# Second attention: the products that add the row maxima, split into pairs of 64-row halves

**Trace summary.** How to read it: one execution, slowest core, us unless ns; L and a number is a source line. 1 busy time by engine, 2 the same in 40 slices (tenths; PEclk the granted TensorE clock), 3 DMA queues, 4 the chain that set the end, 5 groups by cost and what they waited for, 6 DMA issues and landing times. The chain is left out here.

```text
span 1046.7 us, 18230 instructions
## 1 busy us (share of the span) xinstructions
PE 988.8 (94%) x6748; PEld 853.7 (82%) x6748; DVE 630.4 (60%) x1102; ACT 501.2 (48%) x968; POOL 355.3 (34%) x244
## 2 busy tenths in 40 slices
PE   4899999999999999999999999999999969999975
PEld 3879989898998989899898989989877757666554
DVE  6566457556646755664675566467448736777464
ACT  4357336535634643563464366346345115556423
POOL 3344324424432442533344153331246203500050
PEclk9989999999999999999999999999999988999987
DMA  6011002001100300110030011000053056430001
GB/s 221 1 62 41 2 1 100 0 0 60 40 0 0 100 0 0 60 40 0 0 100 0 0 60 60 0 0 2 19 194 108 14 167 161 61 61 1 2 0 41
DMA packets 31460, 46.53 MB, mean 44 GB/s; under 512 B 3520, under 2 KB 15424, under 8 KB 31424
## 3 DMA queue, kind: packets, MB, share of 16 engines
q1 hardware_dynamic: 30848, 46.03, 14.8%
q10 hardware_dynamic: 576, 0.00, 0.0%
HBM read 41.83 MB, written 4.19 MB: 44 GB/s over the span
## 5 line engine op out<-in xcount | busy, mean ns | idle before, releaser
L432 DVE TENSOR_TENSOR ptL<-tbank,ptH 128x512 fp32r<-128x512 f32 x192 | 132.1, 688 | 82.7 <-ACT ptH L292 82.5
L292 ACT ACTIVATE ptH<-tbank 128x512 fp32r<-128x512 f32 x192 | 115.6, 602 | 91.2 <-PE tbank L544 90.7
L544 PE MATMUL tbank<-ident,probs 128*128 128x128 f32 x864 | 131.0, 276 | 5.3 <-DVE qTL L434 2.8
L318 ACT ACTIVATE probs<-score,negmax 128x768 f32<-128x768 f32 x128 | 115.5, 903 | 29.7 <-DVE negmax L445 29.7
L445 DVE TENSOR_REDUCE negmax<-score 128x1 f32<-128x768 f32 x128 | 118.8, 948 | 14.6 <-PE score L74 14.6
L72 PE MATMUL obank<-ptH,vH 128*128 128x256 f32 x384 | 121.4, 316 | 0.0
L544 PEld LDWEIGHTS tbank<-ident,probs 128*128 128x128 f32 x864 | 97.8, 140 | 14.5 <-DVE probs L411 3.0
L403 DVE TENSOR_REDUCE sumsq<-probs 128x2 f32<-128x256 f32 (+1 forms) x80 | 42.0, 526 | 112.0 <-ACT probs L287 71.8
L74 PE MATMUL score<-wkvH,kvT_lo 128*128 128x256 f32 x384 | 108.7, 283 | 0.0
L73 PE MATMUL score<-wkvL,kvT_hi 128*128 128x256 f32 x384 | 108.7, 283 | 0.0
L72 PE MATMUL score<-wkvH,kvT_hi 128*128 128x256 f32 x384 | 108.6, 283 | 0.0
(11 more groups left out here) (257 smaller groups left out, 2320.0 us busy)
## 6 DMA issues: line engine op xcount, KB each, us to landing
wqo_stage<-in_wq SPq DMA_DIRECT2D x9, 1024.0 KB, 5.6
wqo_stage<-in_wo SPq DMA_DIRECT2D x8, 1024.0 KB, 5.0
wkv_stage<-in_wkv SPq DMA_DIRECT2D x9, 512.0 KB, 6.4
a_qS<-q_scratch SPq DMA_DIRECT2D x24, 128.0 KB, 4.9
ctx_stage<-in_ctxT SPq DMA_DIRECT2D x2, 1024.0 KB, 12.8
kS<-k_scratch SPq DMA_DIRECT2D x32, 64.0 KB, 3.3
q_scratch<-qpart SPq DMA_DIRECT2D x16, 128.0 KB, 1.9
wqo_stage<-in_down_w SPq DMA_DIRECT2D x3, 512.0 KB, 3.5
```

Source lines behind the costliest of these rows:

```text
L292: act.activation(out, tbank[c % 2][:], ACT.Copy, scale=scale).then_inc(t_hi, 1)
L318: act.activation(probs[:, m % NP, :], score[m % 2][:, 0:SKV], ACT.Exp, bias=negmax[:, m:m + 1], accum_out=rsum[:, m:m + 1]).then_inc(s_exp, 1)
L432: i = dve.tensor_tensor(out, tbank[c % 2][:], f32(hi), ALU.subtract)
L544: i = pe.transpose(tbank[c % 2][:, n * P:(n + 1) * P], block_in, S.ident[:])
```

**Old kernel.**

| | before |
|---|---|
| median of 3 runs (lowest to highest) | 1049.95 us (1046.86 to 1050.12) |
| the profiled execution's own time | 1048.5 us |
| its span | 1046.7 us |
| granted TensorE clock, mean | 0.978 |
| busy: TensorE products, weight loads | 988.8 us (94%), 853.7 us (82%) |
| busy: VectorE, ScalarE, GpSimd | 630.4 us (60%), 501.2 us (48%), 355.3 us (34%) |
| exponentials of the second attention (64) | 65.5 us busy, 62.1 us of waiting for the maxima's products |
| reductions to maxima of the second attention (128) | 82.1 us busy, 32.5 us of waiting, 32.0 of it for scores |

**Computes.**

```python
q = (query @ Wq).reshape(b, sq, NUM_HEADS, HEAD_DIM).transpose(0, 2, 1, 3)
k = (key @ Wk).reshape(b, sk, NUM_KV_HEADS, HEAD_DIM).transpose(0, 2, 1, 3)
v = (value @ Wv).reshape(b, sk, NUM_KV_HEADS, HEAD_DIM).transpose(0, 2, 1, 3)
k = jnp.repeat(k, rep, axis=1)
v = jnp.repeat(v, rep, axis=1)
scores = jnp.einsum('bhqd,bhkd->bhqk', q, k) * HEAD_DIM ** (-0.5)
probs = jax.nn.softmax(scores, axis=-1)
out = jnp.einsum('bhqk,bhkd->bhqd', probs, v)
out = out.transpose(0, 2, 1, 3).reshape(b, sq, DIM)
return out @ Wo
```

**Patch.** Each product that adds maxima had 128 rows and 256 columns. It becomes two products of 64 rows and 128 columns, one in each half of TensorE's rows, each with the 64 queries whose maxima lie in its partitions. There are thus 8 smaller products instead of 4 for each part h. They are issued in pairs: first each half writes the bank that its own `scores_T` wrote ("own"), then, behind a wait for the semaphore `a_pe_own`, each writes the other bank. TensorE's order in a turn becomes: half of the next scores, both parts of `scores_T`, own maxima of both parts, other maxima of both parts, the output's transposes in every second turn, the other half of the next scores, values. ScalarE's copy of the output and VectorE's `finish` move accordingly.

```diff
             for m in range(NM):
+                if m % 2 == 0 and m >= 4:
+                    copy_o((m - 4) // 2)
                 exp(m, 0)
-                if m % 2 == 1 and m >= 3:
-                    copy_o((m - 3) // 2)
                 exp(m, 1)
+            copy_o(NW - 2)
             copy_o(NW - 1)
...
-            def maxima(m):
-
-                for e in range(4 * m, 4 * m + 4):
+            def maxima(m, t):
+
+                for e in range(4 * m + 2 * t, 4 * m + 2 * t + 2):
                     dve.wait_ge(pe_s, e + 1)
...
-            maxima(0)
+            for t in range(2):
+                maxima(0, t)
             for m in range(NM):
+                if m + 1 < NM:
+                    maxima(m + 1, 0)
                 if m % 2 == 0 and m >= 4:
                     finish((m - 4) // 2)
                 if m + 1 < NM:
-                    maxima(m + 1)
+                    maxima(m + 1, 1)
...
-                pe.wait_ge(s_max, 4 * m + 4)
+            def add_maxima(m, h, own):
+
+                if own:
+                    pe.wait_ge(s_max, 4 * m + 4)
+                else:
+                    pe.wait_ge(pe_own, 2 * m + h + 1)
                 for t in range(2):
-                    for s in range(2):
-                        c = (4 * m + 2 * t + s) % 16
-                        x = pe.matmul(scoreT[h][:, 512 * s:512 * (s + 1)].rearrange("p (k q) -> p k q", k=2)[:, :, t * P:(t + 1) * P],
-                                      negmax[:, c:c + 1].to_broadcast([P, P]),
-                                      ident_r[:].unsqueeze(1).to_broadcast([P, 2, P]), start=False, stop=t == 1)
-                x.then_inc(pe_sT, 1)
+                    for r, rows in enumerate(half_rows):
+                        s = r if own else 1 - r
+                        c, q = (4 * m + 2 * t + s) % 16, t * P + r * P // 2
+                        x = pe.matmul(scoreT[h][:, 512 * s:512 * (s + 1)].rearrange("p (k q) -> p k q", k=2)[:, :, q:q + P // 2],
+                                      negmax[rows, c:c + 1].to_broadcast([P // 2, P]),
+                                      ident_r[rows, r * P // 2:(r + 1) * P // 2].unsqueeze(1).to_broadcast([P // 2, 2, P // 2]),
+                                      start=False, stop=t == 1 and not own)
+                x.then_inc(pe_own if own else pe_sT, 1)
...
             for m in range(NM):
                 if m + 1 < NM:
                     scores(m + 1, 0)
-                scores_T(m, 0)
+                for h in range(2):
+                    scores_T(m, h)
+                for own in (True, False):
+                    for h in range(2):
+                        add_maxima(m, h, own)
+                if m % 2 == 0 and m >= 4:
+                    transpose_o((m - 4) // 2)
+                if m + 1 < NM:
+                    scores(m + 1, 1)
                 if m >= 2:
                     times_v((m - 2) // 2, m % 2)
-                if m + 1 < NM:
-                    scores(m + 1, 1)
-                scores_T(m, 1)
-                if m % 2 == 1 and m >= 3:
-                    transpose_o((m - 3) // 2)
+            transpose_o(NW - 2)
             for h in range(2):
                 times_v(NW - 1, h)
             transpose_o(NW - 1)
```

More of the change, by code:

```diff
@@ L1342, in attn1 @@
     pe_s, s_max, ident_set = sem("a_pe_s"), sem("a_s_max"), sem("a_ident_set")
+    pe_own = sem("a_pe_own")
     pe_sT, s_exp, pe_pv = (sem(f"a_{n}") for n in ("pe_sT", "s_exp", "pe_pv"))
```

**Predicted.** The prediction took TensorE to set the pace, about 3.8 us a turn. Smaller adds save 14 us in 32 turns, the own wait costs 3 and late reductions 2: minus 9 us, 1041 us, 1033 to 1050 in 8 of 10 cases.

**Outcome.** The kernel needs nearly the same time, 0.3% less.

| | before | changed |
|---|---|---|
| median of 12 runs each on one chip (lowest to highest) | 1047.25 us (1043.36 to 1051.33) | 1045.34 us (1042.08 to 1047.31) |
| ratio, with its 95% interval | | 0.997 [0.9956, 0.9985] |
| span of the profiled execution | 1046.7 us | 1044.2 us |
| two turns of the steady loop, in the trace | 7.52 us | 7.11 us |
| first scores to the values products of turn 4 | 21.49 us | 26.77 us |

The kernel is about 0.3% faster, some 3 us by the ratio. The three stretches at the end of the table add up: plus 5.3, minus 6.1, minus 0.8, together minus 1.6 us of the 2.5 us between the two spans. The loop gained and the first turns lost.

What follows compares the result with a forecast made beforehand.

Steps and rivals of the forecast that it cites:

- within 0.3%: Whole kernel: the forecast's middle case, a time within 0.3% of before, chance 0.12, beside faster 0.76 and slower 0.12.
- The gain from the split products: Adding maxima on TensorE: 0.44 us instead of 0.66 per part, 0.44 saved per turn, 14 us in 32 turns.
- The wait between own and other banks: Adding maxima: part 0's own products must finish while part 1's own run, costing 0.1 us a turn, 3 us.
- The late second half of the scores: Next scores' second half after all maxima: reductions start late, a loop of 3.3 to 3.4 us, costing 2 us.

**Why the prediction was right in its direction and too large in its size.**

The forecast was 1041 us, 9 us less than the 1049.95 us then known, with a range of 1033 to 1050 us. The changed kernel takes 1045.34 us, against 1047.25 us of the kernel before beside it, a ratio of 0.997 [0.9956, 0.9985]; repeated, 1045.02 against 1048.91, ratio 0.9962 [0.9943, 0.9982]. So it is faster, inside the range, by 2 to 4 us, less than half of what was forecast. The ratio of 0.997 stands at the edge of what the forecast called within 0.3%, to which it gave a chance of 0.12.

**The main cause of the measured outcome.** Two things stand against each other. The steady loop is shorter by 0.41 us in two turns (7.52 to 7.11 us), 5.3 us from turn 4 to turn 30 and about 6 us over all 32 turns. And the changed kernel spends 6 to 8 us more at the lower TensorE clock of 1.2 GHz (48.0 and 49.7 us in the mean of 12 runs each, against 41.8 and 41.7 us before), at 0.37 to 0.40 us of time for each, which returns about 3 us. The many runs agree with the traces on the first: by a straight line through each kernel's runs (time against time at the lower clock), at 45 us of lower clock the changed kernel takes 1043.4 us and the kernel before on the same chip 1049.5, 6.1 us more. Six minus three is the 2 to 4 us measured.

In steady turns the forecast's sum, 9 us in 32 turns, was 0.56 us in two turns, and 0.41 was measured. There the direction rests in part on errors that cancel: a wait that was priced was not paid and the transposed scores became 0.23 us shorter unforeseen, while the adds saved less than forecast and the scores groups with the wait in them became 0.44 us longer.

**The gain from the split products: the price of a small product right, its source wrong and the sum too large.** The forecast took 0.44 us for one part's adds in place of 0.66, because a pair of 64-row products needs two weight loads at 0.055 us. The trace has 0.90 us for both parts in one turn and 0.98 in the next, so the adds lose 0.67 us in two turns, not 0.88. And the wide products, left as they were and only moved into the new order, fell as well, from 1.32 and 1.23 us in the two turns to 1.13 and 1.04, and the transposed scores from 0.66 to 0.56 a turn. Of the 0.67 us, 0.38 are the order's and 0.29 the split's.

Four and eight transposed scores in 0.33 and 0.56 us make 0.06 us each and 0.10 us for a group; four and eight wide adds in 0.66 and 1.13 us make 0.12 us each and 0.19 us for a group (an estimate from two lengths). The forecast read 0.66 us as four times 0.165 and so put the group's share into each product. Most of that share belongs to the change from one shape of product to another: the same four transposed scores took 0.33 us ahead of 128-row adds and 0.24 us ahead of 64-row ones, four wide adds 0.66 us ahead of 64-row scores and 0.57 us ahead of 128-row transposes, sixteen small adds 0.90 us ahead of scores and 0.98 us ahead of transposes, about 0.09 us for each change. The new order has fewer such changes, and the split, whose adds use 64 rows like the scores on both sides of them, has fewer still. By these prices a pair of small products (0.11 us) costs nearly what one wide product does (0.12 us), so that half the columns save next to nothing by themselves. Why a change costs this the runs do not show.

The Trainium skill, page "TensorE: Matmul & The Clock Gate", Part 3, says that weight loads overlap with running products only where their groups of rows differ. The traces show more overlap than that: eight wide adds, whose loads and products all use 128 rows, start 0.12 us apart, and between them run loads of 0.19 us each; the measurement decides. Sixteen 64-row products with a weight load each pass in 0.90 us, 0.056 us each.

**The wait between own and other banks: not paid.** The forecast gave it 0.1 us a turn, 3 us in all. It costs nothing, as part 1's own products fill the time until part 0's are done. That this is the order's doing is measured: with the split products in the old order each part stood 0.20 us at that wait, its adds took 0.68 to 0.87 us, and the kernel became 0.6% slower than before (ratio 1.0060 [1.0036, 1.0083]). The Trainium skill, page "TensorEngine Tiling (Array Packing)", Gotcha 1, says that different row tiles cannot access the same bank at once and that software has to order them. The kernel's wait does that; no run here tried it without.

**The late second half of the scores: no wait of TensorE.** The forecast gave 2 us to it, from a loop through the reductions of 3.3 to 3.4 us. In the steady turns of the trace TensorE's products do not stop for a maximum; VectorE's idle time fell from 32.5 to 21.9 us, and it has room. Only in the first turns, which have no values products, TensorE stands 0.35 us a turn for a reduction.

**The first step that failed: what the new order puts ahead of the values products.** The forecast moved the output's two transposes and never asked who waits for them. They now stand one group of scores ahead of the values products, which must not write the output bank before VectorE's reciprocal and scaling are done, and so begin 0.40 us late in every second turn, about 6 us in the loop, where the forecast had no term at all. Behind it lies a second limit. With both parts' adds in one block, both exponentials start late and end late, and the next turn's second transposed scores wait for them: 1.94 us of exponentials and 1.27 us of products, a closed loop of 3.2 us a turn. With the transposes issued ahead of the maxima the first wait went, but two turns fell only from 7.11 to 6.99 us, since this loop took over. So, taken away by itself, the wait for the scaling is worth 0.12 us in two turns, not 0.40; ScalarE, busy for 48% of the span, bounds the rest by when its inputs come and not by how busy it is.

**The second step that failed: the first turns.** The sum multiplied a saving at the full clock by 32 turns and had no term for the clock. The loop is entered at the lower clock in both kernels, after 7.1 us in which TensorE idles. In the profiled pair the full clock returned inside 868 to 872 us before and inside 880 to 884 us after, and the values products of turn 4 were reached 5.3 us later. Of these, 2.0 us come with the new order, which issues the first values products later: from the first scores to them it took 13.98 us before, 15.97 and 15.99 us in the two profiles of the changed kernel, and 16.13 us with the new order and the old wide products, whose full clock returned 12.8 us after the first scores as in the kernel before. The other 3.3 us go with the clock: the next two turns took 10.80 us in the changed kernel while its clock was low, 8.20 us in its second profile, where the full clock was back at 876.8 us, and 7.51 us before.

In the runs, all kernels whose first turns add with wide products and that have no filler ahead have 41 to 43 us at the lower clock (before; the new order with wide products, 42.7; the changed kernel with wide products in turns 0 to 5 alone, 41.2), and all whose first turns add with split ones have 48 to 51 us (changed; with earlier transposes, 49.8; split products in the old order, 51.3). Over all of them that is 41.8 ± 0.7 us in 82 runs against 49.7 ± 1.0 us in 46. So the extra time at the lower clock goes with the split and not with the order. That it arises in the first turns rests on one kernel, the one with wide products in turns 0 to 5 alone, whose 41.2 ± 2.6 us stand beside 48.0 ± 1.5; in its own trace the stretch at the lower clock around the loop's start was 23.9 us long, between the 20.5 and 27.3 us of the changed kernel's two profiles. How the split products keep the clock low stays open. The Trainium skill, page "TensorE: Matmul & The Clock Gate", Part 1, says that the array is throttled by default and that its own activity releases it; the trace agrees, as the full clock came back while the loop's first turns ran.

**What stays open.** Wide products in the first six turns brought the time at the lower clock back to that of the kernel before, but the kernel took 1043.88 us against 1045.02 us beside it, inside the noise of both: they cost time at the lower clock themselves (5.15 us for a turn without values, against 4.46 with split products), and whether a smaller number of them pays was not tried. A filler of 26 products ahead of the loop was meant to hold the clock up; it took 11 us, not 6, delayed the loop, and the clock fell in the first turns all the same, so the loop entered at the full clock was not seen.

**What to carry to other kernels.**

When a change reorders a loop, list for each moved group who waits for it and what comes right behind it, and look for the loop through the other engines that the new order closes: a saving on the busiest engine ends at the next such loop, here 3.2 us a turn. Price grouping apart from the work itself, by a run with the old products in the new order, and keep products of one shape together: each change of shape cost 0.09 us here, beside 0.12 us for a 256-column product. And count a saving at the clock that the stretch has: here the kernels with split products spent 8 us longer at the lower clock, which took back half of the gain.

**What the runs showed of the hardware.**

- Eight 128-row products of 256 columns in one block took 1.13 us, and 1.32 us as two blocks of four between 64-row products; eight 64-row products of 256 columns took 0.56 us against 0.66 us.
- A group took about 0.09 us more when the next group used TensorE in another shape: four 64-row products of 256 columns 0.33 us ahead of 128-row products and 0.24 us ahead of 64-row ones; four 128-row products of 256 columns 0.66 us ahead of 64-row products and 0.57 us ahead of 128-row ones.
- Sixteen 64-row products of 128 columns, in pairs, took 0.90 us, 0.11 us a pair, nearly as much as a 128-row product of 256 columns (0.12 us by the difference between eight and four).
- Two dependent groups of 64-row products, the second writing the banks of the first, stood 0.20 us at the wait between them when nothing else was issued in between.
- Kernels whose first turns add with the smaller products have 6 to 10 us more at the lower clock in the mean of 10 to 12 runs, in the old order and in the new. The runs of the kernel before lie up to 10 us apart, and 0.4 us of it goes with each microsecond at the lower clock.
